# Routing the last batch by halves in a two-FFN, one-attention kernel, with moved shared work and interleaved clears

### What does this kernel compute?

```
x = x + 0.5 * ffn(layernorm(x))
x = x + attn(layernorm(x))         # 16 heads of 8, chunks of 32 tokens see the chunk before, their own, the one after
x = x + 0.5 * ffn(layernorm(x))    # the same weights again

def ffn(x):
    shared = silu(x @ shared_w1.T) @ shared_w2.T           # hidden size 512
    top_gates, top_idx = top_k(x @ gate_w.T, 2)            # 2 of 8 experts for each token
    gates = softmax(top_gates), put at top_idx, 0 elsewhere
    selected = sum over experts e of gates[:, e] * (silu(x @ experts_w1[e].T) @ experts_w2[e].T)
    return shared + selected
```

### What was edited?

- The number of shared units ahead of the routed ones goes from 14 to 16 in the first FFN and from 8 to 3 in the last.
- In the last FFN, batch 1 is routed in two halves of 4 tiles: the choice of experts, the ranks, the slots and the scatter each run for tiles 0 to 3 first, then for tiles 4 to 7. The logits of the first half are taken in the last attention block.
- The 8 transfers that clear the ends of the regions are issued between the loads of routed tiles 6, 7 and 8 instead of together ahead of tile 9; they wait for a semaphore of their own.
- Of the projections of attention, those of the second half of batch 0 (norm, turn, values, keys, queries) move from the end of the first FFN into blocks 0 to 2.
- The steps of the list of the 30 later tiles are spread over several units, and the final additions of batch 1 for tiles 0 to 5 stand between the last shared units.

```diff
-FRONT, LEAD = 14, 8
+FRONT, LEAD = B * TILES, 3
...
-            def clear_tails(r):
-
-                for e in range(NEXP):
-                    at = sp.value_load(clear_at[0:1, e:e + 1], min_val=0, max_val=(NEXP * REGION - 1) * P)
-                    sp.dma_start(rows[bass.ds(at, P), :], zero[:, :]).then_inc(cleared, 16)
+            def clear_tail(e):
+
+                at = sp.value_load(clear_at[0:1, e:e + 1], min_val=0, max_val=(NEXP * REGION - 1) * P)
+                sp.dma_start(rows[bass.ds(at, P), :], zero[:, :]).then_inc(cleared, 16)
...
+            CLEAR_AHEAD_OF = {6: range(0, 3), 7: range(3, 6), 8: range(6, NEXP)}
...
                 for j in range(ROUTED):
+                    if j in CLEAR_AHEAD_OF:
+                        sp.wait_ge(tails_ready, r + 1)
+                        for e in CLEAR_AHEAD_OF[j]:
+                            clear_tail(e)
                     if j == FULL:
                         sp.wait_ge(tiles_ready, 2 * r + 2)
-                        clear_tails(r)
                         sp.wait_ge(scattered[1], 16 * 2 * TILES * (r + 1))
...
-            scatter(1, 0, 0, HALF)
+            scatter(2, 0, 0, 2)
             norm_half(R1B1, 1, 0)
-            scatter(1, 0, HALF, TILES)
+            scatter(2, 0, 2, TILES)
             rstd_half(R1B1, 1, 1)
-            scatter(1, 1, 0, TILES)
+            scatter(3, 1, 0, HALF)
+            scatter(4, 1, HALF, TILES)
...
@@ TensorE, attention @@
+                if blk == 1:
+                    pe.wait_ge(half_copied, 2 * A_B0 + 2)
+                    value_proj(A_B0, 0, 1, SIDE_ATTN)
+                if blk == 2:
+                    pe.wait_ge(k_ready, 2)
+                    query_proj(0, 1, SIDE_ATTN)
...
+                if blk == 1:
+                    key_proj(0, 1, SIDE_ATTN)
...
@@ TensorE, last FFN @@
-            units(1, 1, 3)
+            units(1, 1, 2)
+            pe.wait_ge(logits_taken, 4)
+            ranks(3, SIDE_ATTN, HALF)
+            pe.wait_ge(tiles_ready, 3)
+            units(1, LEAD - 1, LEAD)
...
@@ VectorE, last FFN @@
             unit(1, 1)
+            take_ranks(3, SIDE_ATTN, 1, *G3)
             norm_apply(R1B1, 1, 1)
+            token_rows(1, *G3)
             unit(1, 2)
+            third_rows(3)
             unit(1, 3)
-            first_logit(3, SIDE_RUN)
-            first_choice(3)
+            take_logits(4, SIDE_RUN, *G4)
+            first_choice(4, *G4)
...
-            v.wait_ge(y_copied, 2 * UNITS)
-            for t in range(TILES):
-                add_expert(1, 1, t, 0)
-                add_expert(1, 1, t, 1)
+            for t in range(6, TILES):
+                last_combine(t)
```

More of the change, by code:

```diff
@@ L259, in window_part @@
                 for k in range(CPB):
+                    if b == 0 and h == 0 and part == 2 and k == CPB - 1:
+                        sp.wait_ge(v_ready, 2)
                     step, own = divmod(k + part - 1, CPB)
@@ L275, in windows @@
             def windows(b, h):
-                sp.wait_ge(v_ready, 2 * (b + 1))
+                sp.wait_ge(v_ready, 1 if b == 0 and h == 0 else 2 * (b + 1))
                 if b and h:
@@ L378, in norm_half, with scatter @@
                                    ALU.mult).then_inc(xn_ready, 1)
-            def scatter(f, b, lo, hi):
-                pool.wait_ge(route_ready, f * B + b + 1)
+            def scatter(q, b, lo, hi):
+                pool.wait_ge(route_ready, q + 1)
                 for t in range(lo, hi):
@@ L420, in _ @@
             scatter(0, 0, 0, TILES)
-            scatter(0, 1, 0, TILES)
+            scatter(1, 1, 0, TILES)
             gather(0, 0, 0, 6)
@@ L424, in _ @@
             gather(0, 0, 6, TILES)
+            spread_q(0)
             rstd_half(A_B0, 0, 1)
-            for no in range(HALF):
+            for no in range(1, HALF):
                 spread_q(no)
@@ L569, in _ @@
             units(0, 0, 2)
-            exp_gap(0)
+            exp_gap(0, 1)
             units(0, 2, 5)
@@ L574, in _ @@
             units(0, 5, 11)
[L575 to L576 removed]
+            exp_gap(1, 2)
+            units(0, 11, FRONT - 1)
             s.wait_ge(tiles_ready, 1)
             s.wait_ge(w_in, 16 * 2)
[L579 to L580 removed]
+            units(0, FRONT - 1, 18)
+            routed_units(0, 18, 24)
             s.wait_ge(tiles_ready, 2)
[L582 to L583 removed]
+            routed_units(0, 24, 52)
             copy_half(A_B0, 0, 0, SIDE_RUN)
[L585 removed]
+            units(0, 52, 54)
             keys(0, 0, SIDE_RUN)
[L587 removed]
+            units(0, 54, UNITS)
             queries(0, 0, SIDE_RUN)
[L589 to L591 removed]
             for blk in range(BLOCKS):
@@ L594, in _ @@
                 if blk == 13:
-                    exp_gap(2)
-            units(1, 0, 3)
+                    exp_gap(2, 3)
+            units(1, 0, LEAD - 1)
+            s.wait_ge(tiles_ready, 3)
+            units(1, LEAD - 1, LEAD)
             copy_half(R1B1, 1, 1, SIDE_RUN)
[L598 to L603, removed]
+            units(1, LEAD, 7)
+            exp_gap(3, 5)
+            routed_units(1, 7, LEAD + FULL - 1)
             s.wait_ge(tiles_ready, 4)
-            routed_units(1, 16, 46)
-            units(1, 46, UNITS)
+            routed_units(1, LEAD + FULL - 1, 41)
+            units(1, 41, UNITS)
         @block.tensor
@@ L618, in turn_half, with logits, ranks @@
                 last.then_inc(half_turned, 1)
-            def logits(n, b, banks):
-                for t in range(TILES):
+            def logits(n, b, banks, lo=0, hi=TILES):
+                for t in range(lo, hi):
                     if t % HALF == 0:
                         pe.wait_ge(half_copied, 2 * n + t // HALF + 1)
-                    last = pe.matmul(ps[:, banks[0], t * NEXP:(t + 1) * NEXP], xnt[:, b * TILES + t, :], gw[:, :],
-                                     start=True, stop=True)
+                    last = pe.matmul(ps[:, banks[0], (t - lo) * NEXP:(t - lo + 1) * NEXP], xnt[:, b * TILES + t, :],
+                                     gw[:, :], start=True, stop=True)
                 last.then_inc(logits_ready, 1)
[L629 to L634, removed]
+            def ranks(q, banks, tiles=TILES):
+                pe.wait_ge(chosen_ready, q + 1)
+                for t in range(TILES - tiles, TILES):
+                    at = t - (TILES - tiles)
+                    pe.matmul(ps[:, banks[1], (at + 1) * NEXP:(tiles + 1) * NEXP].rearrange("p (t e) -> p t e", e=NEXP),
                               ones_bf[:, :], chosen[:, t:t + 1, :].to_broadcast([P, TILES - t, NEXP]),
-                              start=(t == 0), stop=False, skip_group_check=True)
-                pe.matmul(ps[:, banks[1], 0:(TILES + 1) * NEXP], tri_bf[:, :], chosen[:, :, :].rearrange("p t e -> p (t e)"),
+                              start=(at == 0), stop=False, skip_group_check=True)
+                pe.matmul(ps[:, banks[1], 0:(tiles + 1) * NEXP], tri_bf[:, :],
+                          chosen[:, TILES - tiles:, :].rearrange("p t e -> p (t e)"),
                           start=False, stop=True, skip_group_check=True).then_inc(pos_ready, 1)
@@ L862, in _ @@
             pe.wait_ge(tiles_ready, 2)
-            units(0, FRONT + FULL - 1, 50)
+            units(0, FRONT + FULL - 1, 52)
             turn_half(A_B0, 0, 0, SIDE_RUN)
-            units(0, 50, 51)
+            units(0, 52, 53)
             value_proj(A_B0, 0, 0, SIDE_RUN)
-            units(0, 51, 52)
+            units(0, 53, 54)
             key_proj(0, 0, SIDE_RUN)
-            units(0, 52, 53)
+            units(0, 54, UNITS)
             query_proj(0, 0, SIDE_RUN)
[L871 to L874, removed]
             pe.wait_ge(act_ready, UNITS)
@@ L892, in _ @@
             mix(BLOCKS - 1)
-            units(1, 1, 3)
+            units(1, 1, 2)
+            pe.wait_ge(logits_taken, 4)
+            ranks(3, SIDE_ATTN, HALF)
+            pe.wait_ge(tiles_ready, 3)
+            units(1, LEAD - 1, LEAD)
             pe.wait_ge(x2_ready, BLOCKS)
             turn_half(R1B1, 1, 1, SIDE_RUN)
[L897 to L903, removed]
+            units(1, LEAD, LEAD + 1)
+            pe.wait_ge(pos_taken, 4)
+            logits(R1B1, 1, SIDE_RUN, HALF, TILES)
+            units(1, LEAD + 1, LEAD + 3)
+            ranks(4, SIDE_RUN, HALF)
+            units(1, LEAD + 3, LEAD + FULL - 1)
             pe.wait_ge(tiles_ready, 4)
@@ L943, in over_experts, with rank @@
             def over_experts(a):
[L944 to L951, removed]
+                return a.unsqueeze(2).to_broadcast([P, a.shape[-1], NEXP])
+            def rank(tiles):
+                return const("rank").unsqueeze(1).to_broadcast([P, tiles, NEXP])
@@ L967, in hit_ranks, with best_rank @@
+            def hit_ranks(lo=0, hi=TILES):
                 settle()
-                step(v.tensor_tensor(hit[:, :, :], hit[:, :, :], rank, ALU.mult))
-            def best_rank():
+                step(v.tensor_tensor(hit[:, lo:hi, :], hit[:, lo:hi, :], rank(hi - lo), ALU.mult))
```

(130 more changed lines are left out.)

129 lines of the change are left out of this document (64 added, 65 removed).

### What did one profiled run look like?

How to read it: one execution, slowest core, us unless ns; L and a number is a source line. 1 busy time by engine, 2 the same in 40 slices (tenths; PEclk the granted TensorE clock), 3 DMA queues, 4 the chain that set the end, 5 groups by cost and what they waited for, 6 DMA issues and landing times.

```text
span 407.8 us, 14195 instructions
## 1 busy us (share of the span) xinstructions
PE 356.6 (87%) x4926; PEld 331.0 (81%) x4926; DVE 264.1 (65%) x820; ACT 206.5 (51%) x502; POOL 168.3 (41%) x182
## 2 busy tenths in 40 slices
PE   7899876799999977979999999899986999999950
PEld 7889876799998855868867887789975999999950
DVE  4987874265578844794746378746885466668652
ACT  1232445166665446766677567822444366665310
POOL 3667772000077378433064204851373000373274
PEclk9699999699999998875999689979999699999995
DMA  8911222322243135100130111111123223243323
GB/s 253 411 56 53 77 80 73 90 59 67 79 111 93 51 104 138 50 3 2 24 71 3 32 46 46 35 48 29 32 87 104 66 60 90 74 126 84 91 53 90
DMA packets 41789, 32.04 MB, mean 79 GB/s; under 512 B 5376, under 2 KB 39040, under 8 KB 41472
## 3 DMA queue, kind: packets, MB, share of 16 engines
q1 hardware_dynamic: 37344, 22.36, 18.4%
q0 software_dynamic: 4096, 8.40, 7.6%
q10 hardware_dynamic: 288, 0.44, 0.3%
HBM read 15.77 MB, written 11.86 MB: 68 GB/s over the span
## 4 chain that ended last, share of the span: by engine, by line
PE 58%; DVE 12%; POOL 8%; issue 8%; DMA 5%; ACT 4%; SPq 4%; POOLq 0%; DVEq 0%
PE ps L707 17%; PE ps L691 17%; PE ps L760 7%; PE ps L779 6%; PE ps L737 4%; POOL expert_rows L384 4%; POOL got L398 3%; ACT prob L522 3%; PE ps L674 2%; PE ps L625 2%; SPq L309 2%; PE ps L617 2%; SPq L310 1%; DMA xrow<-expert_rows 1%; DVE nmx L1339 1%
## 5 line engine op out<-in xcount | busy, mean ns | idle before, releaser
L707 PE MATMUL ps<-w,act 128*128 (+1 forms) x880 | 122.5, 284 | 3.8 <-issue 1.9
L496 ACT ACTIVATE th<-ps 128x512 f32<-128x512 f32 x110 | 65.7, 597 | 106.2 <-PE ps L691 105.9
L707 PEld LDWEIGHTS ps<-w,act 128*128 128x128 f32 x880 | 110.9, 198 | 6.5 <-issue 3.2
L398 POOL DMA_INDIRECT got<-expert_out,out_slot_i x64 | 61.0, 953 | 119.0 <-DMA expert_out<-yall 99.3
L1289 DVE SCALAR_TENSOR_TENSOR act<-th,ps 128x512 f32<-128x512 f32 x110 | 75.5, 686 | 31.9 <-ACT th L496 30.5
L691 PE MATMUL ps<-xt,w1u 128*128 128x128 f32 x624 | 85.1, 280 | 7.0 <-issue 6.9
L384 POOL DMA_INDIRECT expert_rows<-xn,slot_i x64 | 63.1, 986 | 56.6 <-DVE slot_i L1054 38.5
L691 PEld LDWEIGHTS ps<-xt,w1u 128*128 128x128 f32 x624 | 78.3, 197 | 8.4 <-issue 8.4
L522 ACT ACTIVATE prob<-ps,nmx 128x96 f32<-128x96 f32 x256 | 62.0, 379 | 25.1 <-DVE nmx L1339 24.9
L488 ACT ACTIVATE w1u<-w 128x512 f32 x78 | 49.1, 630 | 20.6 <-issue 16.6
L760 PE MATMUL ps<-cst,prob 128*96 128x128 f32 x256 | 46.0, 321 | 6.4 <-ACT prob L522 3.3
(11 more groups left out here) (105 smaller groups left out, 311.5 us busy)
## 6 DMA issues: line engine op xcount, KB each, us to landing
xrow<-expert_rows SPq DMA_DIRECT2D x78, 64.0 KB
expert_out<-yall SPq DMA_DIRECT2D x16, 256.0 KB, 2.4
vwin<-vsb SPq DMA_DIRECT2D x44, 72.0 KB
w<-w1t SPq DMA_DIRECT2D x1, 2048.0 KB, 11.3
w<-w2t SPq DMA_DIRECT2D x1, 2048.0 KB, 13.9
expert_rows<-xn,slot_i POOLq DMA_INDIRECT x64, 2.2
expert_rows<-zero SPq DMA_DIRECT2D x16, 64.0 KB
got<-expert_out,out_slot_i POOLq DMA_INDIRECT x64, 2.6
```

The lines of the kernel that those rows point to most:

```text
L398: pool.indirect_dma_start(out=got[:, k, t, :], out_offset=None, in_=yrows[0:(ROUTED if b else FIRST) * P, :], in_offset=bass.IndirectOffse ...
L496: s.activation(th[:, k, :], ps[:, H_BANK + k, :], ACT.Tanh, scale=0.5).then_inc(th_ready, 1)
L707: last = pe.matmul(ps[:, Y_BANK + i % 2, 0:D], act[:, i % 2, c * P:(c + 1) * P], w, start=(c == 0), stop=(c == KCH - 1))
```

### How long did it take before?

| | |
|---|---|
| time, median of 3 runs | 411.22 us (408.82 to 414.18) |
| the profiled execution: time, span | 409.6 us, 407.8 us |
| mean granted TensorE clock | 0.916 |
| PE busy | 356.6 us, 87% |
| VectorE, ScalarE, GpSimd busy | 65%, 51%, 41% |
| chain that ended last | PE 58%, DVE 12%, POOL 8%, issue 8%, DMA 5%, SyncE queue 4% |

### Faster or slower?

Slower: a run takes 1.1% more time than it did.

The changed kernel takes 417.18 us, the median of 20 runs (410.23 to 423.49), beside 411.11 us for the kernel before (20 runs, 405.30 to 416.92). The ratio is 1.011, with a 95% interval of 1.0061 to 1.0159: 1.1% slower (about 4.5 us), where 396 us had been forecast.

A forecast was written before the change was run, and what follows sets the result against it. TensorE was taken to set most of the chain, waiting for routing at three places. Savings of 4 us (first FFN) and 9 us (last FFN), 13 us, plus about 2 us for shorter lists gave 396 us, between 389 and 404.

The forecast's parts named there:

- the clears lie earlier; the tile is turned near 306: Last FFN: scatters by halves end near 302, so the tenth tile is turned near 306 instead of 315.31: 9 us.
- strongest way to be wrong: Moved projections stretch the first attention blocks and clears starve the loads of tiles 6 to 8: 6 us remain, 405 us.
- 4 us of the 7.5: First FFN: about 4 us from the earlier tenth tile plus 3.5 from two units; 4 kept after attention's give-back.
- Five units left for filling the end: Last FFN: five shared units moved behind fill TensorE's nearly empty last 14 us; the gathers still set the end.
- about in time: Last FFN: with five shared units gone from the front, TensorE reaches the tenth tile about when it is ready.
- Two microseconds for shorter lists on VectorE: VectorE: shorter lists save about 2 us, on top of the 13 us from the two FFNs.

The follow-up runs named there:

- the last FFN's part alone: Changed kernel with the first FFN and blocks 0 to 2 of attention put back as in the kernel before: 414.52 us, ratio 1.0087.
- the kernel with the gathers first: Changed kernel with the last eight gathers of batch 1 ahead of the second half's four query spreads on GpSimd: 415.16 us, ratio 1.0156.

### Why was the prediction wrong?

The forecast was 396 us: 4 us kept from the first FFN, 9 us from the last, and about 2 us from shorter lists on VectorE. The changed kernel took 417.18 us, and the kernel before 411.11 us; the ratio is 1.011.

**The main cause is that the last FFN brought none of its 9 us.** The step that failed is that with batch 1 routed by halves "the clears lie earlier; the tile is turned near 306": the tenth routed tile of the last FFN, the first that needs batch 1, was to come 9 us sooner. The scatters did come sooner, by 9.7 us counted from the last mix of attention. But the clears were put between the loads of tiles 6, 7 and 8 (counted from 0) and wait for the totals of the routing, so these loads stood behind them. TensorE idled 4.07 us ahead of tile 6, and VectorE, whose list of the later tiles is now made between those very units, began its last step 37.1 us after the last mix began instead of 28.6 us. From the last mix to the end it took 134.3 us, exactly as before, and 133.1 to 135.3 us in three more kernels with the same last FFN. With the clears moved behind the load of tile 8, and nothing else, the tenth tile was turned 32.9 us after the last mix began, instead of 40.1 in the changed kernel and 41.8 before, and the kernel took 406.89 us, 0.9934 of the kernel before (0.9845 to 1.0024). With the list made at once instead, it took 407.66 us, 0.9971 (0.9894 to 1.0049). So the size of the step, 9 us at the tile, was right (41.8 less 32.9), and the wait in SyncE's queue was not counted. The prediction had named this ("the clears, waiting for late totals, starve the loads of tiles 6 to 8") in its strongest way to be wrong, priced it too low (405 us, together with longer attention blocks), and left out that the list depends on the starved units.

**The gain in the first FFN came, and attention took back nearly all of it instead of about half.** The forecast had the tenth tile of the first FFN 4 us sooner, near 69, and two units, 3.5 us together, out of the way, and counted 4 us of the 7.5 as kept. The first scores came 7.0 us sooner (137.8 instead of 144.8), but made up otherwise: the tile was turned at 71.20, 1.7 us sooner; behind it, eight matmuls took 1.06 us where they had taken 2.07; and some projections no longer stood ahead of the scores. Blocks 0 to 4 of attention then took 47.4 us instead of 38.1 us: 9.3 us lost, where 3.5 us had been counted, and 7.2 us against a second execution of the old instructions (40.2 us). Block 5 began at 185.0 to 186.1 in five kernels with this front, and at 182.9 and 186.0 in two without it, so nothing clear is left of the 7 us. The reason given, that the moved projections stand inside the blocks, was not the whole of it. With 16 shared units in front, a routed unit is the last of the first FFN, its second half was done only behind the first scores, and the norm of the second half, the query spreads and the gathers of batch 1 wait for it. With that half unit ahead of the scores, and nothing else, these blocks took 44.0 us, and the kernel 410.72 us, 1.0021 of the kernel before (0.9922 to 1.0119). Moving the second eight gathers ahead of the spreads did not help (47.0 us for these blocks, 415.16 us in all). The rest, 3.8 to 5.9 us, was not taken apart; TensorE's waits for the moved projections (4.1 us in the kernel with that half unit moved) and VectorE's additions beside GpSimd's spreads are candidates, argued and not shown.

**Five units left for filling the end: right in part.** TensorE is busy nearly to the end, and the gathers set it: from the tenth tile to the end it is 94.2 us, against 92.5 us before and 92.8 to 96.7 us in six more kernels, so the end moves with the tile to within about 4 us. Moving work there saves nothing by itself; it only lets the routed units start sooner, and they did not. That TensorE would reach the tenth tile "about in time" was a little off: with the clears out of the way it came 4.22 us too early, which at about 1.9 us for a unit is work for two more shared units in front. No run tried that.

**Two microseconds for shorter lists on VectorE: none seen.** In the last FFN the list of the later tiles came later, and the list of the result rows, which VectorE had finished at 309.2, ahead of the tenth tile, now stands among the units behind it (331.1 to 333.3). TensorE idles 1.27 us right after it, ahead of 333.76; that the list is the reason is argued from the order of VectorE's work.

**Why 1.1% slower and not equal.** This stays open in part. By the marks, 7.0 us gained, 9.3 us lost and nothing in the last FFN make 2.3 us, and the ratio stands for about 4.5 us. A difference of 2 us is what two executions of the same blocks show (38.1 and 40.2 us), so the marks of single executions cannot place it. With the last FFN's part alone the kernel took 414.52 us, 1.0087 of the kernel before (0.9977 to 1.0197), which does not settle it either.

### What carries over to other kernels?

Before short transfers are threaded between the loads of a queue that works in order, look up when their own input is ready. Here a wait inside SyncE's queue delayed the loads behind it, and VectorE's work that was placed behind the units fed by those loads was delayed too, so that two small waits became one long one (40.1 us to the tenth tile instead of 32.9). When a unit is moved to the front, look at which unit becomes the last, and at what waits for that one. A gain at the start of a stage counts only if the next stage's own inputs come sooner as well.

### What did the hardware show beyond that?

- VectorE's instructions on operands in SBUF took longer beside GpSimd's query spreads. The four norm instructions of the second half took 2.77 us beside three spreads (142.97 to 146.00), where four such instructions took 1.11 us in the last FFN of the kernel before:

```profile
143.56 2.77 DVE L958 TENSOR_SCALAR xn<-x,mv,rstd 128x128 f32<-128x128 f32 x4
```

  In the kernel with the gathers first, two additions took 4.68 us beside 4.02 us of spreads, and 0.59 us just before. The Trainium skill, on the page "SBUF — State Buffer", section "Who interferes with whom", says that a VectorE instruction with two inputs in SBUF contends with a GpSimd instruction that reads SBUF, and that the ports the two share are locked exclusively. By that rule the additions would wait for the spreads, and this case's trace agrees: the second addition ends at 173.70, just behind the last spread at 173.28. Four spreads took 4.02 us there and, from 154.69 on, 4.02 us in the kernel before: no run here shows GpSimd slowed.
- TensorE's matmuls behind a wait of about 4 us ran at half speed: eight took 2.07 us at 307.32 in the changed kernel and 1.06 us elsewhere, which are the two levels of 1.2 and 2.4 GHz; the granted clock of 300 to 340 was 0.78 to 0.79 there. The Trainium skill, "TensorE: Matmul & The Clock Gate", section "What's actually happening", says that the clock is passed at half or at full rate by how busy the engine has been; the trace agrees. The kernel before pays this too: it idled 2.52 us ahead of its tenth tile, and eight matmuls took 2.07 us behind it, at 316.36.
